# Halfword edge counts, scores ahead of the last one-hots, per-tile normalization at stage ends, other orders in heads and convolutions

## What was changed

Counts are scaled by 16 on the way out of PSUM, so that the two counts of a word fall into its two halves, which are read as 16-bit values instead of being shifted and masked:

```diff
-                low = packed[:, group % 2]
-                own.add(nc.vector.tensor_single_scalar(high[:, :, 0:HI], low[:, :, 0:HI], FIELD, ALU.logical_shift_right))
-                own.settle()
-                own.add(nc.vector.tensor_single_scalar(low, low, 2 ** FIELD - 1, ALU.bitwise_and))
-                own.settle()
+                low, high = (fields[:, group % 2, :, :, i] for i in range(2))
                 first, second = g.edges[:, :, 0:LO], g.edges[:, :, LO:N]
                 if group == 0:
-                    own.add(nc.vector.tensor_copy(first, low))
+                    own.add(nc.vector.tensor_single_scalar(first, low, 1 / WIDEN, ALU.mult))
                     ins = nc.vector.tensor_copy(second, high[:, :, 0:HI])
                 else:
-                    own.add(nc.vector.tensor_tensor(first, first, low, ALU.add))
+                    own.settle()
+                    own.add(nc.vector.scalar_tensor_tensor(first, low, 1 / WIDEN, first, ALU.mult, ALU.add))
                     ins = nc.vector.tensor_tensor(second, second, high[:, :, 0:HI], ALU.add)
                 ins.then_inc(decoded, 1)
...
-                own.add(nc.vector.tensor_single_scalar(high[:, t, 0:HI], last[:, t, 0:HI], FIELD, ALU.logical_shift_right))
-                own.settle()
-                own.add(nc.vector.tensor_single_scalar(last[:, t], last[:, t], 2 ** FIELD - 1, ALU.bitwise_and))
                 if t == 0:
                     dve.wait_ge(decoded, GROUPS - 1)
-                own.settle()
-                own.add(nc.vector.tensor_tensor(g.edges[:, t, 0:LO], g.edges[:, t, 0:LO], last[:, t], ALU.add))
-                nc.vector.tensor_tensor(g.edges[:, t, LO:N], g.edges[:, t, LO:N], high[:, t, 0:HI], ALU.add).then_inc(edges_ready, 1)
+                    own.settle()
+                first, second = g.edges[:, t, 0:LO], g.edges[:, t, LO:N]
+                own.add(nc.vector.scalar_tensor_tensor(first, low[:, t], 1 / WIDEN, first, ALU.mult, ALU.add))
+                nc.vector.tensor_tensor(second, second, high[:, t, 0:HI], ALU.add).then_inc(edges_ready, 1)
...
-                    nc.scalar.copy(packed[:, group % 2, t], cnt[t][0:R, 0:LO]).then_inc(unloaded, 1)
+                    nc.scalar.mul(packed[:, group % 2, t], cnt[t][0:R, 0:LO], WIDEN).then_inc(unloaded, 1)
```

In the first stage TensorE does the source features after the first third of group 2; the attention product's scaling and the scores come before the last one-hots, and the scores return in four transfers; the last group is unloaded ahead of the levels of tile 2:

```diff
-            sp.dma_start(src_rows[:].rearrange("p h n -> p (h n)"), spread(source_scores.rearrange("h t r -> (h t r)"), R)).then_inc(rows_in, 16)
+            for h in range(GH):
+                sp.dma_start(src_rows[:, h], spread(source_scores[h].rearrange("t r -> (t r)"), R)).then_inc(rows_in[h], 16)
...
-            source_hots(3, (2,))
-            source_hots(4, (0, 1))
-            unload(3)
-            source_hots(4, (2,))
-            act.wait_ge(score_mm, 1)
-            nc.scalar.mul(scoreT[:].rearrange("t h r -> t (h r)"), aux[2][0:T, 0:GH * R], -1.0).then_inc(score_copied, 1)
             act.wait_ge(kv_mm, 2)
             act.wait_ge(zeros, 1)
-
             for k in range(KB):
                 for b in range(P // MO):
                     q = slice(b * MO, (b + 1) * MO)
                     last = nc.scalar.mul(kv[q, k, q], aux[k][q, q], 1.0 / N)
             last.then_inc(kv_block, 1)
+            source_hots(3, (2,))
+            source_hots(4, (0, 1))
+            unload(3)
+            act.wait_ge(score_mm, 1)
+            nc.scalar.mul(scoreT[:].rearrange("t h r -> t (h r)"), aux[2][0:T, 0:GH * R], -1.0).then_inc(score_copied, 1)
+            source_hots(4, (2,))
...
             act.wait_ge(leaked, 1)
             for t in (0, 1, 3):
                 levels(t)
+            unload(4)
             act.wait_ge(base, 1)
             levels(2)
-            unload(4)
...
-            def count_group(group):
+            def count_group(group, between=None):
                 pe.wait_ge(hot, GROUP * group + 1)
                 count(group, 0, first=True)
                 for i in range(BODIES):
+                    if i == 1 and between:
+                        between()
                     for j in range(UNROLL):
...
-            count_group(2)
-            count_group(3)
-            pe.wait_ge(score_ready, 1)
-            for h in range(GH):
-                mm = nc.tensor.transpose(aux[2][0:T, h * R:(h + 1) * R], g.score_src[:, :, h], g.ident[0:R, 0:R])
-            mm.then_inc(score_mm, 1)
+            def source_features():
+                pe.wait_ge(xt_ready, 1)
+                pe.wait_ge(gat_in, 64)
+                for t in range(T):
+                    for k in range(KB):
+                        mm = nc.tensor.matmul(aux[t // 2][0:R, (t % 2) * D:(t % 2 + 1) * D], g.xT[:, k, t * R:(t + 1) * R],
+                                              w_gat[:, k].rearrange("p h o -> p (h o)"), start=k == 0, stop=k == KB - 1)
+                    mm.then_inc(h_mm, 1)
+
+            count_group(2, source_features)
...
+            count_group(3)
+            pe.wait_ge(score_ready, 1)
+            for h in range(GH):
+                mm = nc.tensor.transpose(aux[2][0:T, h * R:(h + 1) * R], g.score_src[:, :, h], g.ident[0:R, 0:R])
+            mm.then_inc(score_mm, 1)
             pe.wait_ge(kv_block, 1)
             for t in range(T):
+                if t == T - 1:
+                    pe.wait_ge(score_copied, 1)
                 for k in range(KB):
...
+            for t in (0, 1, 3):
                 negated_scores(t)
             last_counts(0)
             last_counts(1)
+            negated_scores(2)
             for t in range(T):
                 maxima(t)
                 if t + 2 < T:
@@ -486,12 +511,15 @@
                     finish(t - 2)
                 if t == 3:
                     negated_scores(t + 1)
+                    standard(t - 3)
             weigh(T - 1)
             finish(T - 2)
+            for t in range(1, T - 1):
+                standard(t)
             finish(T - 1)
-            all_moments(nc, own, g)
+            standard(T - 1)
             dve.wait_ge(edges_mm, T)
-            nc.vector.tensor_reduce(g.deg[:], aux[1][0:R, DEG:DEG + T * T].rearrange("p (t s) -> p s t", t=T), AX.X, ALU.add).then_inc(degrees, 1)
```

The statistics, the power and the normalization go tile by tile into the stage before the join, and spare matmuls stand at its end:

```diff
+def tile_variance(nc, own, w, src, t, done):
+
+    tile_moments(nc, own, w, src, t)
+    own.settle()
+    nc.vector.bn_aggr(w.mv[:, t, :], w.stats[:, t, :]).then_inc(done, 1)
+
+
+def tile_deviations(nc, own, w, eps, var_ready, done):
+
+    for t in range(T):
+        own.eng.wait_ge(var_ready, t + 1)
+        own.add(nc.gpsimd.tensor_single_scalar(w.rstd[:, t:t + 1], w.mv[:, t, 1:2], eps, ALU.add))
+        own.settle()
+        nc.gpsimd.tensor_tensor(w.rstd[:, t:t + 1], w.rstd[:, t:t + 1], w.minus_half[:, t:t + 1], ALU.pow).then_inc(done, 1)
+
+
+def tile_standardize(nc, own, w, src, dst, t, rstd_ready):
+
+    own.eng.wait_ge(rstd_ready, t + 1)
+    own.add(nc.vector.tensor_scalar(dst[:, t, :], src[:, t, :], w.mv[:, t, 0:1], w.rstd[:, t:t + 1], ALU.subtract, ALU.mult))
...
             aggregate(T - 1)
+            pe.wait_ge(edges_turned, T)
+            spare_matmuls(nc, g, aux[2])
...
+def spare_matmuls(nc, g, bank):
+
+    for _ in range(SPARE_END):
+        nc.tensor.matmul(bank[:, 0:P], g.ones[:], g.ones[:], start=True, stop=True)
...
             if not top2:
-                deviation(nc, own, g, nth + 1, 1e-5)
+                own.add(nc.gpsimd.tensor_single_scalar(g.deg[:], g.deg[:], 1.0, ALU.add))
+                own.settle()
+                own.add(nc.gpsimd.tensor_tensor(g.deg[:], g.deg[:], g.minus_half[:], ALU.pow))
+                tile_deviations(nc, own, g, 1e-5, tile_var, tile_rstd)
...
-                all_moments(nc, own, g)
+                for t in range(T):
+                    tile_standardize(nc, own, g, g.x1, g.xn, t, tile_rstd)
...
             last_layer(E - 1, 1, BANKS)
-
-
-def run_heads(nc, inp, g, nth):
+            if not top2:
+                spare_matmuls(nc, g, aux)
...
                 dve.wait_ge(row_added, v + 1)
-                tile_moments(nc, own, g, g.x1, t)
-
-            all_moments(nc, own, g)
+                tile_variance(nc, own, g, g.x1, t, tile_var)
+                if t:
+                    tile_standardize(nc, own, g, g.x1, g.xn, t - 1, tile_rstd)
+            tile_standardize(nc, own, g, g.x1, g.xn, T - 1, tile_rstd)
```

The expert stages no longer wait for the gates before the first use of their output banks, and the heads take the inverse degrees by way of HBM, the self loops later and the split of the features earlier:

```diff
                 split_weights(1, 1, m, first=True)
+            nc.vector.memset(cand[:], 0.0).then_inc(rt_free, BANKS)
             hidden_rest(0, 1)
...
-                for b in range(BANKS):
-                    at = slice(2 * b, min(2 * b + 2, T))
-                    nc.vector.tensor_tensor(gate[:, at], source[:, at], sums[:, at].unsqueeze(2).to_broadcast([R, at.stop - at.start, E]),
-                                            ALU.mult).then_inc(rt_free, 1)
+                own.add(nc.vector.tensor_tensor(gate[:], source[:], over_experts(sums), ALU.mult))
+                own.settle()
...
+            sp.dma_start(dinv_nodes.rearrange("t r -> r t"), g.deg[:], allow_slow_non_contiguous=True).then_inc(dinv_out, 16)
```

(186 more changed lines are left out.)

66 lines of the change are left out of this document (26 added, 40 removed).

## The program it belongs to

```python
xn = _layernorm(x)
x = x + gat(xn, src, dst) + linear_attention(xn)       # 4 heads of edge softmax; 8 heads
x = x + dense_experts(_layernorm(x))                    # 8 experts, three layers each, softmax gate
xn = _layernorm(x)
x = x + gcn3(xn, edge_index) + performer(xn)            # D^-1/2 (A+I) D^-1/2 three times; 8 heads
x = x + top2_experts(_layernorm(x))                     # 6 experts
```

## The kernel as it stood

| what | value |
|---|---|
| median of 3 runs | 774.9 us (774.6 to 775.15) |
| the profiled execution's own time | 773.37 us |
| its span in the profile | 771.4 us |
| mean granted clock | 0.942 |
| TensorE, matmuls | 684.6 us busy (89%) |
| VectorE | 492.3 us (64%) |
| ScalarE | 375.1 us (49%) |
| GpSimd | 229.4 us (30%) |

### Profiler output for the unedited kernel

One profiled execution on the slowest core, in us unless ns is written; L12 is line 12 of the kernel. 1 busy time (PEld: TensorE's weight loads), 2 busy tenths in 40 slices (PEclk: granted clock), 3 DMA queues, 4 the chain that ended last, 5 costly groups with the idle time before them and its releaser, 6 DMA issues. The chain is left out here.

```text
span 771.4 us, 12929 instructions
## 1 busy us (share of the span) xinstructions
PE 684.6 (89%) x4745; PEld 656.8 (85%) x4745; DVE 492.3 (64%) x994; ACT 375.1 (49%) x633; POOL 229.4 (30%) x186
## 2 busy tenths in 40 slices
PE   6997997999599998769999999999786999888985
PEld 5896997899589997669999999999776788878984
DVE  7999996999366564685465556547735533646653
ACT  7975573864155555354465556546221321243551
POOL 0030040000263430564464364455522201062420
PEclk9998998899689999988999999999798999988999
DMA  4000001000062200010111021010055000032100
GB/s 133 9 2 0 1 2 65 1 1 2 3 204 83 68 14 1 29 48 15 61 48 47 28 61 34 27 34 1 1 145 154 1 1 1 0 104 69 41 1 33
DMA packets 30823, 30.32 MB, mean 39 GB/s; under 512 B 4371, under 2 KB 29130, under 8 KB 30660
## 3 DMA queue, kind: packets, MB, share of 16 engines
q1 hardware_dynamic: 30785, 29.81, 12.8%
HBM read 29.15 MB, written 0.65 MB: 39 GB/s over the span
## 5 line engine op out<-in xcount | busy, mean ns | idle before, releaser
L617 PE MATMUL count_cnt<-count_src_space,count_dst_space 125*125 125x313 bf16 x800 | 112.2, 302 | 8.6 <-DVE count_src_space L340 6.1
L617 PEld LDWEIGHTS count_cnt<-count_src_space,count_dst_space 125*125 125x125 bf16 x800 | 108.6, 139 | 11.7 <-DVE count_src_space L340 7.4
L106 DVE TENSOR_TENSOR ffn_hid_lo<-ffn_hid,ffn_hid_hi 128x628 fp32r<-128x628 f32 x56 | 51.1, 915 | 72.0 <-ACT ffn_hid L1067 72.0
L337 DVE TENSOR_SCALAR count_dst_space<-count_node_no,count_dst_f 125x626 bf16<-125x626 f16 x160 | 54.2, 378 | 0.6 <-PE count_cnt L617 0.6
L168 POOL TENSOR_SCALAR g_rstd<-g_mv 125x5 f32<-125x5 f32 x6 | 1.4, 241 | 175.6 <-DVE g_mv L139 175.6
L106 POOL TENSOR_TENSOR heads_w_lo<-first_head_raw,heads_w_hi 128x512 fp32r<-128x512 f32 x32 | 47.3, 1491 | 21.0 <-ACT heads_w_hi L1438 21.0
L106 POOL TENSOR_TENSOR heads_kT_lo<-heads_kT,heads_kT_hi 128x628 fp32r<-128x628 f32 x16 | 24.7, 1544 | 66.3 <-ACT heads_kT L1459 66.3
L514 ACT ACTIVATE count_src_space<-count_away,count_field,count_neg_field 125x314 bf16<-125x314 f16 x75 | 42.6, 641 | 3.6 <-PE count_cnt L617 3.6
L1067 ACT ACTIVATE ffn_hid_hi<-ffn_fm,g_affine 128x628 fp32r<-128x628 f32 x32 | 28.0, 874 | 30.6 <-PE ffn_fm L1134 29.3
L106 POOL TENSOR_TENSOR ffn_w_lo<-ffn_raw,ffn_w_hi 128x512 fp32r<-128x512 f32 x21 | 28.6, 1372 | 44.1 <-DVE ffn_w_hi L929 44.1
L106 POOL TENSOR_TENSOR ffn_w_lo<-first_w,ffn_w_hi 128x512 fp32r<-128x512 f32 x21 | 27.3, 1307 | 40.6 <-DVE ffn_w_hi L929 37.1
(11 more groups left out here) (388 smaller groups left out, 1940.0 us busy)
## 6 DMA issues: line engine op xcount, KB each, us to landing
first_w<-in_L_ffn_expert_w SPq DMA_DIRECT2D x9, 256.0 KB, 4.6
ffn_raw<-in_L_ffn_expert_w SPq DMA_DIRECT2D x9, 256.0 KB, 3.0
first_w<-in_L_ffn_W SPq DMA_DIRECT2D x8, 256.0 KB, 3.7
ffn_raw<-in_L_ffn_W SPq DMA_DIRECT2D x8, 256.0 KB, 2.7
first_head_raw<-in_L_mix_Wk SPq DMA_DIRECT2D x8, 256.0 KB
first_head_raw<-in_L_mix_Wq SPq DMA_DIRECT2D x8, 256.0 KB
first_head_raw<-in_L_mix_Wv SPq DMA_DIRECT2D x8, 256.0 KB
first_head_raw<-in_L_mix_Wo SPq DMA_DIRECT2D x8, 256.0 KB, 3.3
```

Of the source, the lines that this page charges most:

```text
L106: return engine.tensor_tensor(lo[at], whole[at], hi[at].bitcast(F32), ALU.subtract)
L337: ins = nc.vector.tensor_scalar(hot_dst[:, i, :], node_no[:], dst_f[:, c:c + 1], None, ALU.is_equal)
L617: mm = nc.tensor.matmul(cnt[t][0:R, 0:LO], hot_dst[:, i, t * R:(t + 1) * R], hot_src[:, i, 0:LO], start=first, stop=last)
```

## Expected

The prediction took TensorE to bound the kernel almost everywhere, so that only waits of it ending sooner save time. Its terms, 9+4+2+3+3+8+2 = 31 us, gave a forecast of 744 us, range 733 to 755 us.

## Timing with the edit

Change in run time: -5.9%.

| | before | after |
|---|---|---|
| median | 775.02 us (774.6 to 776.83, 4 runs) | 730.4 us (724.29 to 733.21, 4 runs) |
| the profiled execution's own time | 773.37 us | 733.21 us |
| its span | 771.4 us | 731.5 us |
| mean granted clock | 0.942 | 0.956 |
| VectorE busy | 492.3 us | 471.3 us |

The ratio of the times is 0.9409, 95% interval 0.9348 to 0.9471: 44.6 us less, where 31 us had been forecast. The profiled execution is the slowest of the four; the fastest, 724.29 us, had a granted clock of 0.973.

What follows compares the result with a forecast made beforehand.

Steps and rivals of the forecast that it cites:

- The first stage: First stage: TensorE's 6.4 and 5.4 us waits filled, group 4 ending about 12 us earlier, less 2.9 us exposed; net gain 9 us.
- the shorter decode: First stage: shorter decode of the counts relieves VectorE, which is not on the path that bounds; no gain counted.
- The clock behind the waits: Whole kernel: shorter waits should keep more of the granted clock, 0.942 on average; 2 us.
- The exposed levels of tile 2: First stage: levels of tile 2 follow the last unload; four levels, half of the row of eight, stand exposed, costing 2.9 us.
- The joins: Idle 10.9 us before the transposes at two joins shrinks, 4 us for both; 2 us for the join before the heads.
- The convolutions: Convolutions: later GpSimd work and tile-wise starts remove nearly all of a 5.8 us wait; with block-wise row products, 8 us.
- Heads and gates: Heads: features split before the first head, most of a 4.1 us wait removed, 3 us; gates: 3.3 us wait gone, 3 us.

## Review

### Why the prediction was too small

The direction was right, and most of the mechanisms; the time, 744 us in a range of 733 to 755, was too long by 13.6 us against the 730.4 us measured. The main cause of the outcome is the filling of TensorE's waits in two places: the new orders of the first stage together with the halfword counts took 14.5 us off when put alone into the kernel before (760.99 against 775.44 us), and the new convolutions alone 13.9 us (761.2 against 775.08 us).

- **The first stage: 9 us forecast, 14.5 measured alone, 15.3 in the traces. This step failed, and in the traces it is the largest miss.** The forecast put the shorter decode at nothing, because it relieves VectorE, which was held not to be on the path that sets the end. In the profile before this is so: VectorE idles 7.5 us there for the returned scores. But the change itself moves the scores and group 4 forward, and then VectorE is last. With the new orders alone group 4 started as early as in the changed kernel (108.49 against 108.63 us), but VectorE reached the last counts 4.8 us later, TensorE waited 6.9 us for it, and the kernel took 765.56 us, 9.5 us less than the kernel before. Halfword counts alone took 774.43 us, no difference that can be told; both together took 760.99 us. So the saving of VectorE is worth 4.9 us with the new orders (14.5 less 9.5), and without them nothing that can be told. That the orders alone come out near the 9 us forecast is luck: the faster matmuls behind the two waits made up for the late VectorE.
- **The clock behind the waits: 2 us forecast for the whole kernel, 4.9 us in the first stage alone. This term was too small.** The granted clock is 0.77 and 0.74 of full speed in the two stretches with these waits before, and 1.00 after. With spare matmuls in the waits, and the waits not shortened, the two runs of matmuls took the same 4.48 and 2.35 us as in the changed kernel, against 7.15 and 4.53 us before; so it is the clock, not the place. The Trainium skill, "TensorE: Matmul & The Clock Gate", What's actually happening, says that the default state is throttled and that activity releases it; these two runs of matmuls agree. The 4.9 us are those of one execution: in the traces of three other kernels that keep both waits the two runs took 3.2 to 4.0 us more than 4.48 and 2.35. And the kernel with the spare matmuls was 4.6 us slower in all (779.66 against 775.08 us): in its trace the spare work outlasted the waits by some 3.5 and 2.7 us, and the edge attention ran at a clock of 0.82 instead of 0.91. That the one brought the other about is not shown. In the changed kernel, too, the last tile's aggregation took 8.66 us, where it took 6.86 before. What a filled wait gives back in place is not kept for sure.
- **The exposed levels of tile 2: 2.9 us forecast.** Group 4 starts 17.6 us earlier and the first turned weights 15.3 us, so 2.3 us are lost there. The size was about right. In the trace VectorE's work on these levels ends last, at 135.34 us, and ScalarE's at 134.21 us; the forecast named only ScalarE's.
- **The joins: 6 us forecast, about 3 measured.** Only the join ahead of the first experts is much shorter, from the end of the last aggregation to the first product 7.9 us instead of 10.8. At the other two the statistics, power and normalization of the last tile stand ahead of the join instead of behind it and take as long: from the last matmul of the first experts to the heads it is 4.7 us instead of 4.4, and from that of the convolutions to the first product of the second experts 7.4 instead of 7.5. The forecast counted the work that left the far side and too little of what came to the near side.
- **ScalarE's order at the end of the experts: overlooked.** In both expert stages the change also moves ScalarE's copy of the transposed gates behind an unload that it had held up; the forecast has no term for it. Put alone into the kernel before, this brought 3.2 us (771.88 against 775.08 us). The wait that it ended, TensorE's for the hidden layers of the experts, was 5.2 us in all before and is 1.0 us after.
- **The convolutions: 8 us forecast, 10.0 in the traces, 13.9 alone.** The mechanism was right, but one row was misread. The forecast put a stretched VectorE instruction inside TensorE's wait of 5.8 us for the hidden rows. It ran from 577.01 to 581.68 us, and the wait from 580.18 to 585.98 us: the instruction stands at the head of the chain, and three more tiles, 1.4 us apart, passed VectorE and ScalarE behind it before the wait ended. It took 4.67 us beside a GpSimd split of 4.60 us; the same instruction took 0.68 us for the next tiles, when GpSimd was done, and 0.69 us in the kernel with the new convolutions alone, where the split came later. The Trainium skill, "SBUF — State Buffer", Who interferes with whom, says that a VectorE instruction with two SBUF inputs contends with a GpSimd instruction that reads SBUF; the two rows, ending within 0.6 us of each other, agree. How much of the wait the later split took away, and how much TensorE's start tile by tile, was not run apart. Too small was the rest, some 2 us beside the wait: the waits of 1.6 and 2.4 us ahead of two sets of row products are gone as well, and the matmuls behind the long wait, 2.99 us for the first ten before and 1.62 for later ones, no longer start at the lower clock.
- **Heads and gates: 3 us each forecast.** The heads' first part is 4.2 us shorter in the traces. The gates' wait of 3.3 us, in the second experts, is gone, and the products behind it, mostly 0.63 us a pair before, take 0.40 after; from the first product of the second expert of that stage to that of the third it is 12.6 us instead of 16.7. Neither was run alone.

The parts that were run add up to 31.6 us (14.5 + 3.2 + 13.9), if they add, which no run tested. The other 13 us belong to the parts not run and to the clock, and were not taken apart. The times of the changed kernel spread over 9 us, with granted clocks of 0.956 to 0.973; the kernel before kept within 2.2 us beside it, but spread over 7.6 us in another fifteen executions.

### What to carry to other kernels

An engine that idles in the profile is off the critical path only as long as its wait stays; when a change takes that wait away, read again which engine is last there, with the times as they will be. Price a filled wait of TensorE by its idle time and by the slow matmuls behind it, but do not count on keeping the second part: in one kernel here as much was lost elsewhere. Work moved to the near side of a join is saved only if something else runs beside it there.

### What the runs showed of the hardware

Keeping TensorE busy through two waits, 6.4 and 5.4 us, made the matmuls behind them run at the higher clock, 4.48 and 2.35 us instead of 7.15 and 4.53. In the same trace a later, busy stage, the edge attention, ran at 0.82 instead of 0.91, and the kernel was 4.6 us slower in all. With one wait of 2.2 us taken away ahead of it, the last layer of the first experts started at 0.63 us a pair of products instead of 0.47 and 0.40, behind the same idle 0.92 us; but in three kernels that left this stage as it was, part of that layer ran at 0.63 us as well. So which of its two levels, 1.2 or 2.4 GHz, TensorE was granted in a stretch did not follow from the idle time right before it; what else decides was not found.
